# Symmetric attention scores: row tiles that each own their share of blocks, six blocks mirrored

**Profile.** One profiled execution on the slowest core, in us unless ns is written; L12 is line 12 of the kernel. 1 busy time (PEld: TensorE's weight loads), 2 busy tenths in 40 slices (PEclk: granted clock), 3 DMA queues, 4 the chain that ended last, 5 costly groups with the idle time before them and its releaser, 6 DMA issues. The chain is left out here.

```text
span 2543.0 us, 39231 instructions
## 1 busy us (share of the span) xinstructions
PE 2484.8 (98%) x14328; PEld 2362.5 (93%) x14328; DVE 1806.7 (71%) x4620; ACT 1067.7 (42%) x2037; POOL 1192.8 (47%) x1258
## 2 busy tenths in 40 slices
PE   7999999999999999999999999999999999999997
PEld 6998899999999999999999999999999999999897
DVE  4786587865878658786678856778568785687756
ACT  4443534344344443434434444344444443444443
POOL 3245752356514665245642456325554255543444
PEclk9999999999999999999999999999999999999999
DMA  6202251111521224122231222312233022331110
GB/s 218 94 13 106 81 183 66 69 60 62 165 66 72 76 72 135 66 82 86 92 102 59 91 80 97 112 42 91 80 123 107 21 91 80 132 108 40 36 60 25
DMA packets 92558, 218.86 MB, mean 86 GB/s; under 512 B 10960, under 2 KB 44240, under 8 KB 92368
## 3 DMA queue, kind: packets, MB, share of 16 engines
q1 hardware_dynamic: 92368, 216.36, 24.8%
HBM read 189.54 MB, written 26.80 MB: 85 GB/s over the span
## 5 line engine op out<-in xcount | busy, mean ns | idle before, releaser
L565 PE MATMUL bank<-whi,hThi 128*128 128x384 f32 x1536 | 521.1, 339 | 7.4 <-ACT e L754 2.9
L565 PE MATMUL bank<-whi,hTlo 128*128 128x384 f32 x1536 | 517.7, 337 | 0.0
L565 PE MATMUL bank<-wlo,hThi 128*128 128x384 f32 x1536 | 517.7, 337 | 0.0
L1194 POOL TENSOR_TENSOR hTlo<-hTf,hThi 128x512 fp32r<-128x512 f32 x150 | 195.2, 1307 | 240.1 <-ACT hTf L802 236.2
L565 PEld LDWEIGHTS bank<-whi,hThi 128*128 128x128 f32 x1536 | 289.8, 189 | 11.4 <-issue 7.7
L565 PEld LDWEIGHTS bank<-wlo,hThi 128*128 128x128 f32 x1536 | 289.7, 189 | 1.4
L565 PEld LDWEIGHTS bank<-whi,hTlo 128*128 128x128 f32 x1536 | 289.5, 188 | 0.0
L806 ACT ACTIVATE vhi<-bank 128x512 fp32r<-128x512 f32 x192 | 113.0, 594 | 362.7 <-PE bank L565 362.7
L565 PE MATMUL bank<-vhi,hThi 128*128 128x256 f32 (+1 forms) x768 | 239.9, 312 | 5.5 <-issue 5.5
L565 PE MATMUL bank<-vhi,hTlo 128*128 128x256 f32 (+1 forms) x768 | 237.2, 309 | 0.0
L565 PE MATMUL bank<-vlo,hThi 128*128 128x256 f32 (+1 forms) x768 | 237.0, 309 | 0.0
(11 more groups left out here) (140 smaller groups left out, 6325.5 us busy)
## 6 DMA issues: line engine op xcount, KB each, us to landing
whi<-w_kept SPq DMA_DIRECT2D x84, 576.0 KB, 4.0
wlo<-w_kept SPq DMA_DIRECT2D x84, 576.0 KB, 5.0
adjT<-in_adj_t_dram SPq DMA_DIRECT2D x16, 1024.0 KB, 7.8
adj<-in_adj_dram SPq DMA_DIRECT2D x16, 1024.0 KB, 10.0
xin<-in_x_dram SPq DMA_DIRECT2D x32, 384.0 KB, 3.2
out_dram<-x SPq DMA_DIRECT2D x32, 384.0 KB, 2.9
wraw<-in_x_t_dram SPq DMA_DIRECT2D x14, 768.0 KB, 9.2
wraw<-x_rows_kept SPq DMA_DIRECT2D x14, 512.0 KB, 4.2
```

The lines of the kernel that those rows point to most:

```text
L565: ins = pe.matmul(dst, a, c, start=(k == 0), stop=(k == total - 1))
L1194: pool.tensor_tensor(htlo[b][:, c, :], htf[:, relu_done.index[(b, l, c)] % HRING, :], hthi[b][:, c, :].bitcast(F32), ALU.subtract).then_in ...
```

**Starting point.**

| what | before |
| --- | --- |
| time, median of 3 | 2544.78 us (2543.88 to 2546.59) |
| profiled execution: time, span | 2544.81 us, 2543.0 us |
| granted TensorE clock, mean | 0.995 |
| TensorE (matmul) busy | 2484.8 us, 98% |
| VectorE busy | 1806.7 us, 71% |
| ScalarE busy | 1067.7 us, 42% |
| GpSimd busy | 1192.8 us, 47% |

**Task.**

```python
def layer(h, params):                       # layers 0 and 1
    u = jnp.einsum('bid,bjd->bij', h, h) / temper
    a = jax.nn.softmax(u, axis=-1)
    delta = a * adjacency_matrix
    attn = delta / (jnp.sum(delta, axis=-1, keepdims=True) + 1e-10)
    ...                                     # hl, hs, hr = h @ W + b
    ctx = (attn*upper) @ hl + diag(attn)*hs + (attn*lower) @ hr
    return relu(layernorm(ctx) * g + beta)
...
h = jnp.maximum(_layernorm(x), 0.0)
x = x + L0(h, adj)                          # layers 0 and 1
h = jnp.maximum(_layernorm(x), 0.0)
x = x + L1(h, adj)                          # layers 2 and 3
```

**Change tried.** Row tile 0 now computes blocks 0 to 2, tile 1 blocks 1 to 3, tile 2 blocks 2 and 3, and tile 3 blocks 0 and 3 (a strided operand). Six blocks are mirrored instead of five, and every row tile holds at least one. ScalarE copies after each of the four row tiles instead of after the first two; TensorE completes all four rows after the first V, so that row 0's exponential and, in layer 1, its maximum are now behind that point; the maximum of row 0 moves from section E to section F on VectorE. The signal `own_done`, one for each row tile, takes the place of `row1_done`.

```diff
-    ROW_KEYS = [(b, l, t) for s, b, l in LOOP if l in SOFT and s in "EF" for t in ([0] if s == "E" else range(1, NT))]
+    ROW_KEYS = keys("F", SOFT, NT)
+    OWN = [(0, 1, 2), (1, 2, 3), (2, 3), (0, 3)]
+    MIRRORED = [(0, 1), (0, 2), (1, 2), (1, 3), (2, 3), (3, 0)]
...
             def complete_scores(b, l, it):
-                pe.wait_ge(above_done.sem, above_done.at(e_turn(it, b, l), (b, l, 1)))
-                for t in range(1, NT):
+                pe.wait_ge(above_done.sem, above_done.at(e_turn(it, b, l), (b, l, NT - 1)))
+                for t in range(NT):
                     dst = bank[bank_of[("U", b, l, t)]]
-                    for j in range(min(t, NT - 2)):
-                        ins = pe.transpose(dst[:, j * P:(j + 1) * P], (upper, lower)[j][:, t - 1 - j, :], ident[:, :])
+                    for k, (i, j) in enumerate(MIRRORED):
+                        if j == t:
+                            ins = pe.transpose(dst[:, i * P:(i + 1) * P], (upper, lower)[k // NT][:, k % NT, :], ident[:, :])
                     ins.then_inc(full["U"].sem, 1)
...
-                        to = slice(min(i * P, S - MIN_COLS), S)
+                        step = OWN[i][1] - OWN[i][0]
+                        def own(a):
+                            return a.rearrange("p (t q) -> p t q", q=P)[:, OWN[i][0]:OWN[i][-1] + 1:step, :]
                         dst = open_bank(job, it, last)
-                        ins = split_product(dst[:, to], [(hthi[b][:, c, cols], htlo[b][:, c, cols], hthi[b][:, c, to], htlo[b][:, c, to])
-                                                         for c in range(NC)])
-                        if i == 0:
-                            ins.then_inc(full["U"].sem, 1)
-                        if i == 1:
-                            ins.then_inc(row1_done.sem, 1)
+                        split_product(own(dst[:, :]), [(hthi[b][:, c, cols], htlo[b][:, c, cols], own(hthi[b][:, c, :]), own(htlo[b][:, c, :]))
+                                                       for c in range(NC)]).then_inc(own_done.sem, 1)
...
             def softmax_exp(b, l, t, it):
-                act.wait_ge(nmax_done.sem, nmax_done.at(e_turn(it, b, l) if t == 0 else it, (b, l, t)))
+                act.wait_ge(nmax_done.sem, nmax_done.at(it, (b, l, t)))
...
             def plain_exp(b, l, t, it):
-                act.wait_ge(full["U"].sem, full["U"].at(e_turn(it, b, l) if t == 0 else it, (b, l, t)))
+                act.wait_ge(full["U"].sem, full["U"].at(it, (b, l, t)))
...
-                    act.wait_ge(full["U"].sem, full["U"].at(it, (b, l, 0)))
-                    act.activation(upper[:, 0:NT - 1, :], source_of("U", b, l, 0)[:, P:S].rearrange("p (j q) -> p j q", q=P),
-                                   ACT.Copy).then_inc(above_done.sem, 1)
-                    act.wait_ge(row1_done.sem, row1_done.at(it, (b, l, 0)))
-                    act.activation(lower[:, 0:NT - 2, :], source_of("U", b, l, 1)[:, 2 * P:S].rearrange("p (j q) -> p j q", q=P),
-                                   ACT.Copy).then_inc(above_done.sem, 1)
+                    for t in range(NT):
+                        held = [k for k, (i, j) in enumerate(MIRRORED) if i == t]
+                        first = MIRRORED[held[0]][1]
+                        place = (upper, lower)[held[0] // NT][:, held[0] % NT:held[-1] % NT + 1, :]
+                        act.wait_ge(own_done.sem, own_done.at(it, (b, l, t)))
+                        act.activation(place, source_of("U", b, l, t)[:, first * P:(first + len(held)) * P].rearrange("p (j q) -> p j q", q=P),
+                                       ACT.Copy).then_inc(above_done.sem, 1)
...
-                if s == "E" and l in MAXED:
-                    dve.wait_ge(above_done.sem, above_done.at(it, (b, l, 0)))
-                    row_max(b, l, 0, it)
...
-                    for t in range(1, NT if l in MAXED else 1):
+                    for t in range(NT if l in MAXED else 0):
                         row_max(b, l, t, it)
```

More of the change, by code:

```diff
@@ L278, in program @@
         full = {k: signal("full_" + k, ROW_KEYS if k == "U" else [(b, l, i) for kk, b, l, i in jobs if kk == k], 1,
-                          {"U": 1}.get(k, 0))
+                          {}.get(k, 0))
                 for k in ("T", "U", "M", "V", "HS", "D", "C", "UA", "UB")}
-        row1_done = signal("row1_done", keys("E", SOFT, 1), 1, 1)
+        own_done = signal("own_done", keys("E", SOFT, NT), 1, NT)
         masks_done = ctx.enter_context(nc.semaphore("masks_done"))
@@ L290, in program @@
         nmax_done = signal("nmax_done", MAX_KEYS)
-        above_done = signal("above_done", keys("E", SOFT, 2), 1, 2)
+        above_done = signal("above_done", keys("E", SOFT, NT), 1, NT)
         exp_done = signal("exp_done", keys("F", BOTH, NT))
@@ L717, in _ @@
             pe.wait_ge(const_done, 3)
-            turns(pe, run, [*full.values(), row1_done])
+            turns(pe, run, [*full.values(), own_done])
         def source_of(kind, b, l, i):
```

**Effect.** The edit hardly moved the run time (+0.43%).

The changed kernel takes 2556.49 us (median of 6 runs, 2554.53 to 2557.6); the kernel before, in all its runs up to then, 2546.66 us (6 runs, 2543.88 to 2548.18). The ratio is 1.0043, with a 95% interval of 1.0033 to 1.0053: slower by some 10 us. The forecast was 2549 us, with a range of 2540 to 2555 and slower by over 0.2% at 0.38. It was built on the three runs of the kernel before known then, with a median of 2544.78 us; some 2 us of the distance from 2549 to 2556.49 us are this difference between two sets of runs of that kernel.

What follows compares the result with a forecast made beforehand. TensorE, busy 98% of the span, seemed to set the time, but its waits absorb most savings. A delay of 8 us less 3 to 4 us saved gave 4 us slower: 2549 us, range 2540 to 2555.

Steps and rivals of the forecast that it cites:

- The mechanism: Layer 0, graph 0: ScalarE stays in section E until row 3 is out, delaying normalisation and exponentials; 8 us over the program.
- the first pair of graphs: Start of the program: score sections were to gain a little, with no delay counted; the delay was taken 7 times.
- the other three sections: Score sections other than layer 0, graph 0: normalisation waits for its own statistics longer than the copies last; no delay.
- The saving on TensorE: Each of 32 score sections: matmuls about 0.5 us shorter, one more transpose 0.11 us; 0.4 us less, 12 us in all.
- Three of four sections give nothing back: Three of a pair's four score sections: TensorE already waits behind them, so earlier scores only lengthen the wait.
- The delay of layer 0, graph 0: Exponentials end about 1.2 us later and VectorE passes this to TensorE's wait; 7 times 1.2 us, 8 us.
- the hold: Section E, layer 0, graph 0: ScalarE stays until row 3 is out; its last copy ends some 1.7 us later.
- the sum: Whole program: 8 us of delay less 3 to 4 us of kept savings, 4 us slower.
- The strongest way to the other side: VectorE's chain has hidden slack, the delay vanishes and most sections keep 0.4 us: 2534 us; faster had chance 0.18.
- the exponential behind the mirrors: Layer 0, graph 0: exponentials already held 0.5 us of waiting for the mirrors, so they end about 1.2 us later.

**Why the prediction was wrong.**

The mechanism was right, and the size was too small: 2549 us was forecast, 4 us above the kernel before, and 2556.49 us was measured, some 10 us above it (ratio 1.0043, interval 1.0033 to 1.0053). The term that was furthest off is the first pair of graphs, which was to gain a little and lost 1.74 us.

**The main cause.** ScalarE's program is in order, and the change makes it copy a block out of the last row tile of the scores. In layer 0 of a pair's first graph the next thing on ScalarE is a normalisation that was ready to run, and behind it the exponentials on which VectorE's longest unbroken stretch hangs; the changed kernel begins that normalisation 1.57 us later, and TensorE's wait for the low attention parts grows from 0.43 to 1.93 us in the fourth pair (3.2 to 13.7 us over the program). With only the copies of the last two row tiles moved to VectorE in that one section, the kernel took 2545.39 us, the same as before (ratio 1.0000, interval 0.9991 to 1.0010). With only that hold put into the kernel before, it took 2563.19 us (1.0071, 1.0054 to 1.0087). In the other three sections the forecast saw no hold, because the normalisation behind them waits for its own statistics; in the changed kernel it still waited 0.91 to 4.06 us for them in the fourth pair.

**The saving on TensorE** was forecast at 0.4 us per score section. Measured, the section is 0.47 to 0.50 us shorter and the sixth transpose costs 0.11 us. This was right.

**Three of four sections give nothing back, because TensorE waits behind them for a chain that began at the previous context.** Right. In an ordinary pair the sections of layer 0, graph 1, and of layer 1, graph 1, are each some 0.38 us shorter, and the waits behind them grow by as much: for row 0's exponential from about 0.31 to 0.66 us, for the self values from 0.55 to 0.93 us. Only layer 1 of graph 0 keeps its 0.37 us. With the last two copies on VectorE in that one section, TensorE still had the 12 us less work (32 times 0.37 us) and the kernel was no faster than before: its waits had grown by 10.8 us.

**The delay of layer 0, graph 0, was put at 1.2 us per pair: 1.7 us for the hold, less 0.5 us for which the exponentials had waited for the mirrors.** From the first value product to the end of the context the pair took 1.85 us more, and the section had saved 0.47 us before that, so the pair lost 1.3 to 1.4 us there. The parts came out otherwise than summed. The normalisation was 1.57 us late instead of 1.7. The exponentials lost their wait for the mirrors, and the value eviction behind them was 0.96 us late, less than the 1.2. VectorE's low value part, which waits for that eviction, was as late; then VectorE's first masking, which now ran beside GpSimd's additions for the previous graph, took 1.13 instead of 0.67 us, and the lag was 1.42 us. GpSimd's four additions take 4.8 us in both traces; they start with the gains, which had lost the full 1.57 us, and so now reach into the masking. In the seven later pairs of all five traces this masking took 0.67 us where the additions had ended before it (14 of 14 times) and 1.07 to 1.14 us where they had not (21 of 21 times). "SBUF — State Buffer" of the Trainium skill, section "Who interferes with whom", says that a VectorE instruction with two inputs in SBUF contends with a GpSimd instruction that reads SBUF; the trace agrees, with 0.67 against 1.13 us for the same masking. The masking was in no term of the sum. Over seven pairs 1.35 instead of 1.2 us is 1 us.

**The step that failed most is the first pair.** The sum counted the delay for the seven later pairs alone and gave the first pair "a little" gain; measured, it was 1.74 us slower. There ScalarE's next work behind the same section is not a normalisation but the rounding of the first weights, and the hold delays that too: it began 0.78 us later, TensorE's first value product 0.77 us later, and behind it TensorE's clock stood at half for 6.8 us instead of 3.4. With the hold alone put into the kernel before it also stood at half for 6.8 us there; in the profiles of the three kernels without the hold it was 3.4 us or none. Against the gain of up to 1 us that its sections were given, the first pair is some 2.5 us of the 5.75 us by which the sum (4 us) fell short of the profile's 9.75 us.

**The clock was not in the sum at all.** In two of the seven later pairs the two waits at the context were followed by a stretch at half clock, and layer 0 lost 1.98 and 1.87 us there instead of 1.35 us: 1.1 us. (In another pair it lost only 0.95 us, since the kernel before had waited 0.67 us for row 0's exponential there and not 0.31.) The rest is spread: layer 1 and the layers behind it gave back 2.1 us in the seven later pairs where the sum had 7 times 0.4 us for them, in one pair because the wait for the self values grew to 1.31 us, and the sum itself was rounded down.

**The strongest way to the other side**, slack in VectorE's chain that the trace hides, did not hold: from its first low value part on, VectorE was without a gap in both traces up to the low attention parts.

**What the exponential behind the mirrors costs.** It was counted only as a correction of the hold. The kernel before with this wait alone took 2549.94 us (1.0019, 1.0010 to 1.0029), 0.6 us per pair. In the changed kernel the two do not add: ScalarE leaves the hold after the mirrors are complete. With the last two copies on VectorE instead, layer 0 of a pair was still 0.53 us longer than before. But 0.4 us of this is the masking, which took 1.07 us there because VectorE's own copies kept its gains back by 0.77 us; the value eviction behind the exponentials was 0.14 us later than before, counted from the start of the section, which the change makes 0.48 us shorter. So without the hold and without copies on VectorE the change would lose some 0.1 to 0.2 us per pair there; this is an estimate from these numbers, and no run shows it. An order in which ScalarE normalises between its copies was not tried.

**What to carry to other kernels.**

An engine at 97% busy is not thereby the limit at every point: list the places where it waits, and ask of each saving which of these waits comes next behind it; here 24 of 32 savings (those of three of the four sections of each pair) ended in one. When work is dealt out more evenly over tiles, look at who consumes the last tile: an in-order engine that now has to see the last one before it goes on carries the delay to whatever stands behind it in its program, which may belong to another graph. And count the start of the program by itself, since what follows the same section there can be other work.

**What the runs showed of the hardware that was not expected.**

Short waits in a busy stretch of TensorE cost more than their length, but not each time. In the changed kernel the windows of TensorE around the context of the sixth pair (busy us, granted clock, DMA share, GB/s) were:

```profile
1626.00:1629.00 3.00, 1.51 (x8) 1.00 1.05 395
1629.00:1631.00 2.00, 1.53 (x5) 0.61 0.23 74
1631.00:1633.00 2.00, 2.00 (x8) 0.54 0.00 0
1633.00:1636.00 3.00, 3.00 (x18) 1.00 0.00 0
```

TensorE had waited 0.77 and 1.19 us within the 3 us ahead; as the second wait ended the clock fell to half, that is from 2.4 to 1.2 GHz, for some 3.4 us, and the spacing of the 386-wide matmuls went from 0.18 to 0.32 us. This happened behind two of seven such pairs of waits here and three of seven with the hold alone (there layer 0's context lost 3.2 us instead of 1.7), and behind none of the single waits of 0.4 to 1.2 us in layer 0's contexts in the other three traces. At another place, the end of the first pair, where every trace has a wait of 2.0 to 2.3 us, the clock fell to half for 3.4 us in one trace of the five, the one with the last copies on VectorE. "TensorE: Matmul & The Clock Gate" of the Trainium skill, in its part 1, tells of two clocks, 1.2 and 2.4 GHz, granted by how busy the engine has lately been; the trace agrees on the two levels.

The strided moving operand (blocks 0 and 3 of row tile 3) and the strided PSUM output cost nothing that these traces show: all 576 matmuls of 256 columns in the score sections of the changed kernel have a mean of 281 ns in row tile 2 and 283 ns in row tile 3, as before, and follow one another at 0.12 us, as before.
